# 32-row TensorE tiles for two block-diagonal attention products, with fillers and a memset placed anew, in a fused six-block kernel

## The chip, the cores and the metric

The kernel runs on one core of one Trainium2 chip. The metric is the device time of one execution in microseconds. A core has TensorE (PE; its weight loads are PEld), VectorE (DVE), ScalarE (ACT), GpSimd (POOL) and a queue engine for transfers (SP). Each engine runs its own list of instructions in order and waits on semaphores for the others.

## The reference

Six blocks follow one another on `x` (2 x 128 x 128): a cross-attention over 2048 context rows, a gated slot attention, a mixture of experts, a second cross-attention, a transformer layer, and a second mixture of experts. The change touches the second and the fifth.

```python
# gated slot attention: H = 8 heads, DK = 16, M = 64 slots
def step1(hk, t):
    q_t, k_t, s_t, g_t = t
    hk = hk * jnp.exp(g_t)[:, :, None, :] + k_t[..., :, None] * s_t[..., None, :]
    ok = jnp.einsum('bhk,bhkm->bhm', q_t, hk)
    return (hk, ok)
...
q = jax.nn.silu(x @ Wq).reshape(b, n, H, DK)
k = jax.nn.silu(x @ Wk).reshape(b, n, H, DK)
log_f = jax.nn.log_sigmoid(f).reshape(b, n, H, M)
s = 1.0 - jnp.exp(log_f)
...
# transformer layer: 16 heads of 8, softmax over the queries
scores = jnp.einsum('bthd,bshd->bhts', q, k) * softmax_scale
attention = jax.nn.softmax(scores, axis=-2)
post = jnp.einsum('bhts,bshd->bthd', attention, v)
```

## The kernel before

All is held in SBUF after the first loads; the two batches of 128 rows stand side by side. The order of work on each engine is written out by hand in one function for each engine, and every dependence is a semaphore (`st(name)`) or a numbered milestone (`reached`).

**Gated attention.** The recurrence is solved by halving: for each of 7 levels, a masked copy of the 128 x 128 matrix A^T of every head (queries times keys, `AT`, 16 matrices side by side) multiplies the decayed slots. A^T comes from one product for each batch: the keys (all 128 rows, 8 heads of 16) against the queries written out once for each head with the other heads' rows set to zero (`qblk`, 1024 columns for each batch, VectorE, L1718). TensorE does four such products of 512 columns (L1168), each of which shows as two records. VectorE copies A^T to SBUF in two halves (L1726, L1734); between them stands `lf`, the log of the forget gate (L1731), for which ScalarE runs a chain of functions with table loads (L723 to L736). TensorE then makes six decay products (L1180), ScalarE exponentiates them (L741), VectorE multiplies them with the slots (X, L1756), `masked_products` (L405) masks A^T for a turn, on VectorE or, in turns 1, 3 and 5, on GpSimd, and L1200 does 32 records of products for a turn, of which there are eight (seven levels and one more). Ahead of all this stands a LayerNorm: `ln` on GpSimd (L517), two scalings on VectorE (L1604), transposes (L928), a copy (L633), projections (L1144 to L1158). GpSimd's `am_clear` memset (L574) clears the second of the two buffers `AM` of the masked A^T; `qblk` lies in the first. After the LayerNorm VectorE converts the mask of a later attention (L1713, L1714).

**Last attention.** Scores of 16 heads of 8 are made in the same manner: `query_blocks` (L423) writes 4 heads' masked queries at a time, four such on VectorE and two on GpSimd, and ScalarE eight single heads (L880); eight score products of 512 columns follow on TensorE (`key_scores`, L1468). VectorE takes maxima over the queries (L2028) and subtracts them for half the heads (L2034, which signals `s_sub`), ScalarE exponentiates (L887 for eight heads at once, L892 one by one), VectorE sums and scales the values (L2041 to L2045), and L1484 multiplies. The banks that L1484 writes in strips are set to zero by ScalarE (L884).

`keep_busy` (L935) is a run of bf16 products of 512 columns whose results nobody reads, put where TensorE would wait; they are called fillers here.

## Time and profile before

| | us |
|---|---|
| median of 3 runs | 583.08 |
| the runs | 579.48, 583.08, 583.91 |
| profiled execution, whole time | 580.84 |
| its span, first to last instruction | 578.8 |
| TensorE busy | 512.8 (89%) |
| VectorE busy | 360.4 (62%) |
| ScalarE busy | 316.1 (55%) |
| GpSimd busy | 135.0 (23%) |

TensorE's share counts the fillers and the time in which a record is in the pipeline, so it is no measure of how full the engine is. The span is a row of stages with different limits; what a stage costs is read from its own rows.

### The profile page before, as it was taken

To read this page: it belongs to the slowest core of one execution; us is meant where nothing else is said; L and a number is where in the kernel's file an instruction comes from. 1 tells how busy PE (TensorE), PEld (TensorE's weight loads), DVE (VectorE), ACT (ScalarE), POOL (GpSimd) and SP (SyncE) were. 2 spreads that over 40 slices of the span, in tenths; PEclk is the share of its full clock that TensorE was granted. 3 is DMA by queue.
4 is the path that set the end of the run, shared out by engine and by line. 5 is a ranking of instruction groups with operands and counts; after the bars stand their busy time and mean duration, and the time that the engine had idled before them with its cause. 6 is when DMAs were issued, how large, how long until landed. Compare 5 with 4: busy or idle time off the path is not lost. (4 is left out here: it accounts for less than half of the span.)

```text
span 578.8 us, 11524 instructions
## 1 busy us (share of the span) xinstructions
PE 512.8 (89%) x4533; PEld 317.5 (55%) x4542; DVE 360.4 (62%) x889; ACT 316.1 (55%) x614; POOL 135.0 (23%) x129
## 2 busy tenths in 40 slices
PE   6878899999888999889899789999987999878897
PEld 2632444444543779585555346575543657525697
DVE  4747888888047578875866775536766554593411
ACT  4746887778628332621765644456864445073542
POOL 3401830000011121462555600006760000020000
PEclk9999999999999999987999999999998999999899
DMA  8454446200000000000000000000000000430000
GB/s 309 100 127 100 94 101 202 97 3 2 3 1 0 1 2 1 0 2 1 0 1 1 0 1 2 1 2 1 1 0 1 1 2 2 182 163 1 1 2 9
DMA packets 4369, 21.98 MB, mean 38 GB/s; under 512 B 1086, under 2 KB 1606, under 8 KB 3286
## 3 DMA queue, kind: packets, MB, share of 16 engines
q1 hardware_dynamic: 4156, 20.73, 12.0%
q8 instruction: 36, 0.59, 0.4%
q0 software_dynamic: 160, 0.52, 0.4%
q14 instruction: 17, 0.14, 0.1%
HBM read 14.30 MB, written 0.13 MB: 25 GB/s over the span
## 5 line engine op out<-in xcount | busy, mean ns | idle before, releaser
L1664 DVE CUSTOM_DVE_ANT_0 mask<-PS,maskq 128x512 bf16<-128x512 f32 x128 | 83.0, 688 | 23.2 <-PE PS L1017 19.4
L707 ACT ACTIVATE mask<-PS 128x512 f32<-128x512 f32 x128 | 74.3, 596 | 19.5 <-PE PS L1057 15.0
L597 POOL TENSOR_TENSOR tiny<-tiny,halves 128x8 f32<-128x8 f32 x34 | 55.6, 1636 | 93.0 <-DVE tiny L1824 92.9
L1947 DVE CUSTOM_DVE_ANT_0 R<-PS,mask 128x512 f32<-128x512 f32 (+1 forms) x60 | 33.8, 608 | 30.4 <-PE PS L1337 30.2
L1337 PE MATMUL PS<-R 64*128 64x512 f32 (+1 forms) x160 | 40.1, 586 | 4.3 <-DVE tiny L1947 4.1
L779 ACT ACTIVATE R<-PS 128x512 f32<-128x512 f32 x34 | 20.3, 597 | 38.2 <-PE PS L1254 36.5
L1073 PE MATMUL PS<-mask,R 128*9 128x128 f32 x1024 | 40.7, 274 | 0.0
L835 ACT ACTIVATE R<-R,tiny 128x2176 f32<-128x2176 f32 x12 | 25.2, 2103 | 24.6 <-DVE tiny L1954 24.6
L1364 PE MATMUL PS<-R 128*64 128x128 f32 x544 | 38.5, 280 | 0.1
L1364 PEld LDWEIGHTS PS<-R 128*64 128x64 f32 x544 | 28.9, 136 | 17.3 <-ACT R L831 7.9
L517 POOL TENSOR_TENSOR tiny<-tiny,halves 128x2 f32<-128x2 f32 x10 | 7.1, 710 | 126.5 <-DVE tiny L1579 126.5
L1254 PE MATMUL PS<-w,w_ctx 128*128 128x512 f32 x64 | 35.4, 635 | 0.0
L935 PE MATMUL PS<-c 128*128 128x512 bf16 x133 | 31.8, 379 | 3.7 <-ACT R L892 2.3
L1049 PE MATMUL PS<-R,c 64*64 64x512 bf16 x256 | 26.2, 399 | 9.1 <-ACT mask L707 8.0
L1823 DVE TENSOR_REDUCE tiny<-R 128x8 f32<-128x512 f32 x34 | 23.2, 684 | 17.3 <-ACT R L779 17.2
L1258 PE MATMUL PS<-w,w_ctx 128*128 128x512 f32 x64 | 33.6, 606 | 0.0
L1351 PE MATMUL PS<-c,R 128*128 128x128 f32 x204 | 30.0, 282 | 3.6 <-DVE R L1963 2.4
L831 ACT ACTIVATE R<-PS 128x512 f32<-128x512 f32 (+1 forms) x48 | 21.3, 485 | 20.5 <-PE PS L1351 20.2
L1200 PEld LDWEIGHTS PS<-R 128*128 128x128 f32 x256 | 29.1, 192 | 1.2 <-DVE R L405 1.2
L1200 PE MATMUL PS<-R 128*128 128x64 f32 x256 | 29.5, 274 | 0.4 <-DVE R L405 0.4
L1073 PEld LDWEIGHTS PS<-mask,R 128*9 128x9 f32 x1024 | 22.0, 90 | 13.7 <-ACT mask L707 10.1
L1245 PEld LDWEIGHTS PS<-c,R 128*128 128x128 f32 x136 | 16.6, 142 | 23.5 <-DVE R L1831 12.8
(330 smaller groups left out, 1012.9 us busy)
## 6 DMA issues: line engine op xcount, KB each, us to landing
R<-R SPq DMA_DIRECT2D x96, 64.0 KB
R<-in_w_dram SPq DMA_DIRECT2D x1, 4608.0 KB, 13.9
w<-in_w_dram SPq DMA_DIRECT2D x1, 2989.5 KB, 12.6
w_ctx<-in_ctxT_dram SPq DMA_DIRECT2D x4, 512.0 KB, 6.4
rows<-in_rows_dram SPq DMA_DIRECT2D x1, 996.0 KB, 11.3
c<-in_c_dram SPq DMA_DIRECT2D x1, 656.5 KB, 8.9
w<-in_c_dram SPq DMA_DIRECT2D x1, 576.0 KB, 9.2
R<-R POOLq DMA_DIRECT2D x2, 256.0 KB, 7.3
```

Source lines behind the costliest of these rows:

```text
L597: pool.tensor_tensor(rnk1[:, n % 2, :], ssk1[:, n % 2, :], halves[:, 0:8], ALU.pow).then_inc(st("krn"), 1)
L707: act.activation(PT0[:, i % 3, :], PS[:, P2_BANKS[i % 3], :], ACT.Exp).then_inc(st("exp0"), 1)
L935: pe.matmul(PS[:, bank, :], identb, c16[:, 0:512], start=True, stop=True, skip_group_check=True)
L1073: mm = pe.matmul(PS[32 * k:32 * k + 9, bank, j * P:(j + 1) * P], V9[:, b, 2 * cc + q, 4 * g + 2 * pp + j, :], PT0[:, i % 3, k * P:(k + 1) ...
L1200: mm = pe.matmul(PS[:, 2 * (i % 2) + g // HG, (g % HG) * M:(g % HG + 1) * M], AM[:, i % 2, g, :], src_x, start=True, stop=True, skip_group ...
L1254: pe.matmul(bank_of(K_BANKS, n), rows_c, W1("Wkv")[:, 0:INNER], start=True, stop=True)\
L1258: pe.matmul(bank_of(V_BANKS, n), rows_c, W1("Wkv")[:, INNER:2 * INNER], start=True, stop=True)\
L1337: mm = pe.matmul(PS[:, 2 * (u % 2) + j, 0:n], q1T[r, p, :], kT1[r, p, k * 512:k * 512 + n], start=True, stop=True, tile_position=(64 * j, 0))
L1351: mm = pe.transpose(PS[:, TURN_BANKS[i % 3], q * P:(q + 1) * P], SC[(2 * pair + j) % 6][:, c * P:(c + 1) * P], ident)
L1364: mm = pe.matmul(PS[64 * j:64 * j + 64, 5, p * S:(p + 1) * S], V1[:, c, h * HD1:(h + 1) * HD1], PT1[:, v % 2 * 2 + j, q * P:(q + 1) * P], ...
L1664: v.tensor_tensor_reduce(junk[:, i % 2, :], PS[:, P1_BANKS[i % 3], :], maskq[:, c * 512:(c + 1) * 512], 1.0, LOWEST, ALU.add, ALU.max, mx0 ...
L1947: v.tensor_tensor_reduce(SC[m % 6][:, k * 512:k * 512 + n], PS[:, 2 * (u % 2) + j, 0:n], mask1[:, pair // PAIRS1, k * 512:k * 512 + n], 1. ...
```

## The change

In the gated attention the queries are written out only twice (2 heads in each group of 32 rows, 256 columns for a batch), and A^T comes from eight products of 32 rows and 256 columns on four row tiles, each tile into a bank of its own. The value and gate projections move to bank 7. VectorE copies A^T for each batch, both ahead of `lf`; the masked product of turn 0 follows `lf` directly, ahead of the slots. Fifteen fillers into bank 7 stand behind the products. GpSimd's memset waits for the LayerNorm and clears all of `AM` but the masked queries: 3584 instead of 2048 elements a row. In the last attention the queries are written out four times (4 heads in each group of 32 rows) by one instruction for each batch, VectorE's and GpSimd's; the other four of their kind and ScalarE's eight go. Eight score products of 32 rows and 512 columns take the place of the eight of 128 rows. The two banks are set to zero by products with a zero weight (5 and 9 of them) instead of by ScalarE, and the fillers are 2 instead of 4 and 7 instead of 10.

```diff
@@ -117,14 +117,14 @@
            ("ln1g", 128), ("ln1b", 128), ("ln2g", 128), ("ln2b", 128), ("bps", 128)]
-CONST32 = [("ident", P), ("mean", P), ("centre", P), ("row01", 2), ("sec", LEVELS), ("seg", LEVELS * P), ("hb16", HG), ("hb8", HS)]
+CONST32 = [("ident", P), ("mean", P), ("centre", P), ("row01", 2), ("sec", LEVELS), ("seg", LEVELS * P), ("hb16", 2), ("hb8", 4)]
 CONST16 = [("identb", P), ("pick", (LEVELS + 1) * P)]
 
 MILESTONES = {
     "pe": ["q_psum", "f1_psum", "qk_psum", "f_psum", "v_psum", "gate_psum", "sT_psum", "ov_psum", "goT_psum", "go_out",
             "s_proj", "attn_out", "lin2", "gateT_psum", "gbias"],
     "pool": ["maskq", "mt_ready"],
-    "dve": ["c16", "q_split", "pv_clear", "o_zero", "v_ready", "gate_raw", "at_first", "lf_ready", "at_second", "gms", "go_ready",
+    "dve": ["c16", "q_split", "pv_clear", "o_zero", "v_ready", "gate_raw", "at_first", "at_second", "lf_ready", "gms", "go_ready",
             "kv_dead", "gates", "x_final"],
@@ -295,7 +295,7 @@
         g1 = a1.take(2 * B * S).rearrange("p (s n) -> p s n", s=2)
-        qblk = AM[:, 0]
+        qblk = AM[:, 0, 0:2 * B].rearrange("p (b j) t -> p b j t", b=B)
         a2 = Arena(R2)
@@ -340,7 +340,7 @@
         vs = a2.take(B * D).rearrange("p (b n) -> p b n", b=B)
-        qblks = a2.take(B * HS * S).rearrange("p (b h t) -> p b h t", b=B, h=HS)
+        qblks = a2.take(B * 4 * S).rearrange("p (b h t) -> p b h t", b=B, h=4)
         Ps = a2.take(B * HS * S).rearrange("p (b h t) -> p b h t", b=B, h=HS)
@@ -417,12 +417,10 @@
 
-        def query_blocks(engine, engine_name, b, u, q):
-
-            h = slice(8 * u + 4 * q, 8 * u + 4 * q + 4)
-            engine.tensor_tensor(qblks[:, b, h], qTs[:, b * S:(b + 1) * S].unsqueeze(1).broadcast_to([P, 4, S]),
-                                 hb8[:, h].unsqueeze(2).broadcast_to([P, 4, S]), ALU.mult)\
-                .then_inc(st(f"qblks_{engine_name}"), 1)
+        def query_blocks(engine, b):
+
+            engine.tensor_tensor(qblks[:, b], qTs[:, b * S:(b + 1) * S].unsqueeze(1).broadcast_to([P, 4, S]),
+                                 hb8.unsqueeze(2).broadcast_to([P, 4, S]), ALU.mult).then_inc(st(f"qblks_{b}"), 1)
 
@@ -571,7 +569,8 @@
             pool.wait_ge(st("pv_done"), ITEMS)
-            pool.memset(AM[:, 1], 0.0).then_inc(st("am_clear"), 1)
+            pool.wait_ge(ln_done, 2)
+            pool.memset(AM.rearrange("p s g t -> p (s g t)")[:, 2 * B * S:], 0.0).then_inc(st("am_clear"), 1)
             for i in POOL_TURNS:
@@ -620,8 +619,7 @@
             pool.wait_ge(st("qs_ready"), 1)
-            for q in range(2):
-                query_blocks(pool, "pool", 1, 1, q)
+            query_blocks(pool, 1)
             for k in range(7, 10):
@@ -876,12 +874,8 @@
             act.wait_ge(st("qs_ready"), 1)
-            for h in range(8):
-                act.activation(qblks[:, 1, h, :], qTs[:, S:2 * S], ACT.Identity, scale=hb8[:, h:h + 1])\
-                    .then_inc(st("qblks_act"), 1)
-
-            for b in range(B):
-                act.activation(PS[:, POST_BANKS[b], :], seg[:, 0:512], ACT.Copy, scale=0.0).then_inc(st("post_zero"), 1)
+
+
             for b in range(B):
@@ -1151,24 +1145,25 @@
             for b in range(B):
-                mm = pe.matmul(PS[:, 4, b * P:(b + 1) * P], xT[:, b * P:(b + 1) * P], W1("gv"), start=True, stop=True)
+                mm = pe.matmul(PS[:, 7, b * P:(b + 1) * P], xT[:, b * P:(b + 1) * P], W1("gv"), start=True, stop=True)
             mm.then_inc(mark("v_psum"), 1)
             pe.wait_ge(st("g1_ready"), 2)
             for b in range(B):
-                mm = pe.matmul(PS[:, 5, b * P:(b + 1) * P], g1[0:DK, 1, b * P:(b + 1) * P], wl[:, SLOTS:SLOTS + D],
+                mm = pe.matmul(PS[:, 7, 256 + b * P:256 + (b + 1) * P], g1[0:DK, 1, b * P:(b + 1) * P], wl[:, SLOTS:SLOTS + D],
                                start=True, stop=True)
             mm.then_inc(mark("gate_psum"), 1)
 
-            for b in range(B):
-                pe.wait_ge(st("qblk"), b + 1)
-                if b:
-                    reached(pe, "v_ready")
-                    reached(pe, "gate_raw")
-                for q in range(2):
-                    mm = pe.matmul(PS[:, 2 + 2 * b + q, :], kT[:, b * P:(b + 1) * P],
-                                   qblk.rearrange("p g t -> p (g t)")[:, b * 1024 + q * 512:b * 1024 + (q + 1) * 512],
-                                   start=True, stop=True)
-                mm.then_inc(st("a_psum"), 1)
+            pe.wait_ge(st("qblk"), 1)
+            for b in range(B):
+                for i in range(4):
+                    r = slice(32 * i, 32 * i + 32)
+                    mm = pe.matmul(PS[:, 2 + i, b * 256:(b + 1) * 256], kT[r, b * P:(b + 1) * P],
+                                   qblk[r, b].rearrange("p j t -> p (j t)"), start=True, stop=True, skip_group_check=True,
+                                   tile_position=(32 * i, 0))
+            mm.then_inc(st("a_psum"), 1)
+            reached(pe, "v_ready")
+            reached(pe, "gate_raw")
+            keep_busy(7, 15)
             reached(pe, "lf_ready")
@@ -1452,33 +1447,35 @@
 
+            def zero_bank(b, n):
+
+                for _ in range(n):
+                    pe.matmul(PS[:, POST_BANKS[b], :], mask1[:, 1, KEYS:KEYS1], c16[:, 0:512], start=True, stop=True,
+                              skip_group_check=True)
+
             def key_scores(b):
+                pe.wait_ge(st(f"qblks_{b}"), 1)
                 if b:
                     pe.wait_ge(st("vs_ready"), 1)
                 for u in range(2):
                     if 2 * b + u == 3:
+                        zero_bank(0, 5)
                         pe.wait_ge(st("s_sub"), 1)
                     for q in range(2):
-                        if b == 0:
-                            pe.wait_ge(st("qblks_dve"), 2 * u + q + 1)
-                        elif u == 0:
-                            pe.wait_ge(st("qblks_act"), 4 * (q + 1))
-                        else:
-                            pe.wait_ge(st("qblks_pool"), q + 1)
-                        mm = pe.matmul(PS[:, S_BANKS[2 * b + u] + q, :], kTs[:, b * P:(b + 1) * P],
-                                       qblks[:, b].rearrange("p h t -> p (h t)")[:, (2 * u + q) * 512:(2 * u + q + 1) * 512],
-                                       start=True, stop=True)
+                        r = slice(64 * u + 32 * q, 64 * u + 32 * q + 32)
+                        mm = pe.matmul(PS[:, S_BANKS[2 * b + u] + q, :], kTs[r, b * P:(b + 1) * P],
+                                       qblks[r, b].rearrange("p h t -> p (h t)"), start=True, stop=True,
+                                       tile_position=(64 * u + 32 * q, 0))
                     mm.then_inc(st("s_psum"), 1)
 
-            keep_busy(2, 4)
+            keep_busy(2, 2)
             key_scores(0)
             key_scores(1)
+            zero_bank(1, 9)
             for b in range(B):
                 pe.wait_ge(st("s_exp"), 2)
-                keep_busy(3, 10 - 7 * b)
+                keep_busy(3, 7 - 4 * b)
                 pe.wait_ge(st("vn_ready"), b + 1)
-
-                pe.wait_ge(st("post_zero"), b + 1)
                 for h in range(HS):
@@ -1714,25 +1711,21 @@
             v.wait_ge(st("qk_ready"), 2)
-            for b in range(B):
-                v.tensor_tensor(qblk[:, b * HG:(b + 1) * HG, :],
-                                qT[:, b * S:(b + 1) * S].unsqueeze(1).broadcast_to([P, HG, S]),
-                                hb16.unsqueeze(2).broadcast_to([P, HG, S]), ALU.mult).then_inc(st("qblk"), 1)
-            reached(v, "v_psum")
-            v.tensor_copy(vv[:, :, :], PS[:, 4, 0:256].rearrange("p (b n) -> p b n", b=B)).then_inc(mark("v_ready"), 1)
+            v.tensor_tensor(qblk, qT.rearrange("p (b t) -> p b t", b=B).unsqueeze(2).broadcast_to([P, B, 2, S]),
+                            hb16.unsqueeze(1).unsqueeze(3).broadcast_to([P, B, 2, S]), ALU.mult).then_inc(st("qblk"), 1)
             reached(v, "gate_psum")
-            v.tensor_copy(sgate[:, :, :], PS[:, 5, 0:256].rearrange("p (b n) -> p b n", b=B)).then_inc(mark("gate_raw"), 1)
+            v.tensor_copy(vv[:, :, :], PS[:, 7, 0:256].rearrange("p (b n) -> p b n", b=B)).then_inc(mark("v_ready"), 1)
+            v.tensor_copy(sgate[:, :, :], PS[:, 7, 256:512].rearrange("p (b n) -> p b n", b=B)).then_inc(mark("gate_raw"), 1)
             v.wait_ge(st("a_psum"), 1)
-            v.tensor_copy(AT[:, 0:HG, :].rearrange("p g t -> p (g t)"), PS[:, 2:4, :].rearrange("p a n -> p (a n)"))\
-                .then_inc(mark("at_first"), 1)
+            for b in range(B):
+                v.tensor_copy(AT[:, b * HG:(b + 1) * HG, :].rearrange("p (i j) t -> p i (j t)", j=2),
+                              PS[:, 2:6, b * 256:(b + 1) * 256]).then_inc(mark("at_second" if b else "at_first"), 1)
             reached(v, "f_psum")
             v.wait_ge(st("lf_step"), 1)
             reached(v, "lf_ln")
             v.scalar_tensor_tensor(lf[:, :], PS[:, 0:2, :].rearrange("p a n -> p (a n)"), 0.0, fa[:, :], ALU.min,
                                    ALU.subtract).then_inc(mark("lf_ready"), 1)
-            v.wait_ge(st("a_psum"), 2)
-            v.tensor_copy(AT[:, HG:2 * HG, :].rearrange("p g t -> p (g t)"), PS[:, 4:6, :].rearrange("p a n -> p (a n)"))\
-                .then_inc(mark("at_second"), 1)
+            masked_products(v, 0)
             reached(v, "expf")
@@ -1757,7 +1750,7 @@
                     v.engine_nop().then_inc(st("x_ready"), 1)
-                if i not in POOL_TURNS:
+                if i and i not in POOL_TURNS:
                     masked_products(v, i)
@@ -2046,9 +2039,7 @@
 
-            for u in range(2):
-                for q in range(2):
-                    query_blocks(v, "dve", 0, u, q)
+            query_blocks(v, 0)
             step(v.tensor_tensor(vs[:, :, :], PS[:, 6, 0:256].rearrange("p (b n) -> p b n", b=B), rowb("ipbv"), ALU.add))
@@ -2105,8 +2096,8 @@
     pick[:, LEVELS, :] = np.eye(P)
-    hb16 = (p[:, None] // DK == np.arange(HG)[None]).astype(np.float32)
-    hb8 = (p[:, None] // HDS == np.arange(HS)[None]).astype(np.float32)
+    hb16 = (p[:, None] // DK % 2 == np.arange(2)[None]).astype(np.float32)
+    hb8 = (p[:, None] // HDS % 4 == np.arange(4)[None]).astype(np.float32)
     row01 = (p[:, None] % 16 // 8 == np.arange(2)[None]).astype(np.float32)
```

## Rows read from the trace of the kernel before

**Rows 1.** the page, granted TensorE clock over the span in 40 slices (tenths)

```profile
PEclk9999999999999999987999999999998999999899
```

**Rows 2.** stretches; PE, PEld, DVE, ACT, POOL busy us (instructions), clock, DMA share, GB/s

```profile
160.00:188.50 28.50, 23.93 (x121) 10.34 (x120) 17.34 (x25) 15.89 (x23) 5.07 (x3) 1.00 0.00 1
...
267.00:274.20 7.20, 7.20 (x19) 4.06 (x19) 3.14 (x8) 1.19 (x2) 2.51 (x1) 0.53 0.01 2
...
434.00:438.00 4.00, 3.32 (x10) 1.90 (x12) 0.77 (x4) 0.69 (x1) 0.00 (x0) 0.57 0.00 0
...
512.00:524.00 12.00, 9.19 (x86) 4.10 (x86) 10.10 (x12) 9.69 (x37) 0.00 (x0) 1.00 0.00 0
```

**Rows 3.** timeline, 166 to 173 us: start, duration (us), engine, line, operation [idle <-releaser]

```profile
166.15 3.40 PE L935 MATMUL PS<-c 128*128 128x512 bf16 x15
...
168.62 1.79 POOL L574 MEMSET R<- 128x2048 f32 x1
168.69 1.87 DVE L1604 TENSOR_SCALAR xn<-x,tiny 128x128 f32<-128x128 f32 x2 [0.91 <-POOL tiny L517]
...
170.62 0.44 PE L928 MATMUL PS<-c,xn 128*128 128x128 f32 x2 [1.07 <-DVE xn L1604]
170.67 2.23 DVE L1714 TENSOR_SCALAR mask<-R 128x4096 bf16<-128x4096 uint8 x1
```

**Rows 4.** timeline, 175 to 192 us, place A

```profile
175.31 2.36 DVE L1718 TENSOR_TENSOR R<-R,c 128x1024 f32<-128x1024 f32 x2 [2.41 <-ACT R L724]
...
176.75 3.70 PE L1168 MATMUL PS<-R 128*128 128x512 f32 x8
...
181.23 1.23 DVE L1731 SCALAR_TENSOR_TENSOR R<-PS,R 128x1024 f32<-128x1024 f32 x1 [1.24 <-ACT R L734]
...
182.51 5.62 PE L1180 MATMUL PS<-R,c 128*128 128x512 f32 x12 [2.06 <-DVE R L1731]
...
183.67 2.58 POOL L405 TENSOR_TENSOR R<-R,c 128x1024 f32<-128x1024 f32 x1 [13.26 <-DVE R L1734]
...
185.23 2.10 DVE L1756 TENSOR_TENSOR R<-R 128x1024 f32<-128x1024 f32 x1 [0.96 <-ACT R L741]
...
187.54 0.59 PE L1180 MATMUL PS<-R,c 128*128 128x512 f32 x1
188.52 3.79 PE L1200 MATMUL PS<-R 128*128 128x64 f32 x32 [0.39 <-DVE R L405]
```

**Rows 5.** timeline, 215 to 218 us, a memset beside a two-input VectorE product

```profile
215.95 1.80 POOL L579 MEMSET R<- 128x2048 f32 x1 [0.66 <-PE PS L1186]
216.40 1.23 DVE L1756 TENSOR_TENSOR R<-R 128x1024 f32<-128x1024 f32 x1
```

**Rows 6.** timeline of TensorE, row tiles (439 us) and column tiles (161 us)

```profile
439.31 1.13 PE L1337 MATMUL PS<-R 64*128 64x512 f32 x4 [0.49 <-DVE tiny L1947]
...
160.94 0.30 PE L1073 MATMUL PS<-mask,R 128*9 128x128 f32 x4
```

**Rows 7.** timeline, 503 to 515 us, place B

```profile
503.35 0.60 DVE L1604 TENSOR_SCALAR xn<-x,tiny 128x128 f32<-128x128 f32 x2 [0.81 <-POOL tiny L517]
...
507.12 0.69 DVE L423 TENSOR_TENSOR R<-R,c 128x512 f32<-128x512 f32 x1
507.17 1.55 POOL L423 TENSOR_TENSOR R<-R,c 128x512 f32<-128x512 f32 x1 [3.85 <-DVE R L2020]
507.94 1.06 PE L1468 MATMUL PS<-R 128*128 128x512 f32 x2
509.32 1.12 PE L1468 MATMUL PS<-R 128*128 128x512 f32 x2 [0.33 <-DVE R L423]
...
511.69 1.22 DVE L2028 TENSOR_REDUCE tiny<-PS 128x8 f32<-128x1024 f32 x1
...
514.20 1.06 ACT L887 ACTIVATE R<-R 128x1024 f32<-128x1024 f32 x1 [3.62 <-DVE R L2034]
```

More of the change, by code:

```diff
@@ L1716, in _ @@
             v.wait_ge(st("qk_ready"), 2)
[L1717 to L1727 removed]
+            v.tensor_tensor(qblk, qT.rearrange("p (b t) -> p b t", b=B).unsqueeze(2).broadcast_to([P, B, 2, S]),
+                            hb16.unsqueeze(1).unsqueeze(3).broadcast_to([P, B, 2, S]), ALU.mult).then_inc(st("qblk"), 1)
+            reached(v, "gate_psum")
+            v.tensor_copy(vv[:, :, :], PS[:, 7, 0:256].rearrange("p (b n) -> p b n", b=B)).then_inc(mark("v_ready"), 1)
+            v.tensor_copy(sgate[:, :, :], PS[:, 7, 256:512].rearrange("p (b n) -> p b n", b=B)).then_inc(mark("gate_raw"), 1)
+            v.wait_ge(st("a_psum"), 1)
+            for b in range(B):
+                v.tensor_copy(AT[:, b * HG:(b + 1) * HG, :].rearrange("p (i j) t -> p i (j t)", j=2),
+                              PS[:, 2:6, b * 256:(b + 1) * 256]).then_inc(mark("at_second" if b else "at_first"), 1)
             reached(v, "f_psum")
```

2 lines of the change are left out of this document (removed).

## The prediction

> **What bounds the kernel now.** I read the page first: the slices of the span with the granted clock [rows 1]. The chain that ended last is followed there for one instruction only, so the path is taken from the timeline, in the two places that the diff touches. There the reader is to ask of each row what ended the idle time in front of it. The stretches with their clock came next [rows 2], because fast and slow TensorE stretches are worth microseconds here.
>
> Place A is the gated attention, 166 to 189 us. The path is: LayerNorm rows (VectorE L1604), transposes, the small projections, ScalarE's chain to the log of the forget gate, lf (VectorE L1731), six decay products, and the first 32 level products (TensorE L1200). TensorE, VectorE and ScalarE each idle in turn, so it is a chain of latencies.
>
> Two waits stand out. L1604 starts at 168.69, 0.07 us after GpSimd's memset (L574, to 170.41), and takes 1.87 us [rows 3]; the same two instructions take 0.60 us later [rows 7]. And L1200 starts 0.39 us after TensorE's last decay has ended, held by the first masked product (VectorE L405) [rows 4].
>
> Place B is the last attention, 503 to 524 us. From 511.69 VectorE (L2028, L2034, ...) and from 514.20 ScalarE (L887, then sixteen exponentials) work nearly without a gap to the end of the softmax; before, they wait for the masked queries and the score products. So what counts is when the first L2028 starts [rows 7].
>
> **The change part by part. Place A, upstream.** The memset now waits for the second L1604. The pair then takes 0.60 instead of 1.87 us, ending near 169.3. TensorE's 15 fillers end at 169.55 with their pipeline tail [rows 3], so the transposes start near 169.4 instead of 170.62: **1.2 us**. All that follows on this chain hangs on the transposes and shifts by as much: the queries and keys that L1718 waits for come at 174.1 instead of 175.3, lf at 180.0 instead of 181.23.
>
> The memset also grows from 2048 to 3584 elements a row, 1.79 x 3584/2048 = 3.1 us, and lands beside the mask conversion L1714 (2.23 us) [rows 3]. What is queued behind it on GpSimd is the masked product for turn 1, needed much later. Whether it hurts VectorE: beside a memset of the same size a two-input product took its usual 1.23 us [rows 5], but L1604 stood still until the memset ended [rows 3]. L1714, like L1604, has one input. If it gets there first, nothing is lost. If the memset does, L1714 runs from 172.5 to 174.7 and the new masked query follows at 174.7 to 175.4 instead of 174.1 to 174.8. TensorE's stream does not come to the products before 175.5 anyway (176.75 less 1.2 [rows 4]). Cost 0 to 0.1 us; I take 0. The Trainium skill (SBUF — State Buffer, Who interferes with whom) has it that a VectorE instruction in a two-port mode, `tensor_scalar` among them, and a GpSimd instruction lock each other out for the whole instruction, whoever is first. By that rule the memset only changes its victim, and the sum is the one with the 0.1 us; L1604 agrees with it (1.87 against 0.60 us).
>
> **Place A, the products.** Two masked queries (2.36 us, to 177.67) become one of 512 elements, 0.69 us [rows 4, 7]. Four products over 128 rows (L1168, 8 records, 3.70 us; one alone takes 0.59, so they start every 0.44) become eight of 256 columns on four 32-row tiles. No row has 32-row tiles. Two 64-row tiles ran side by side: 4 records of 512 columns in 1.13 us [rows 6], where L1168's steps would give 3 x 0.44 + 0.59 = 1.9. Four column tiles did too: 4 records of 128 columns in 0.30 us [rows 6]. Four side by side give 0.44 x 2 + 0.2 = 1.1 us, in pairs 2, one by one 3.7. I take 1.1, as the four column tiles are nearest. The products then end near 176.7, the two copies to SBUF (1.23 us each, as L1731 takes for 1024 elements out of PSUM [rows 4]) run to 179.1, and lf is free to start at 180.0: 0.9 us of slack, which covers the pairs too. So the faster products themselves are worth nothing on the path; they make room.
>
> **What the room is used for.** The second copy (L1734) stood behind lf, which ended at 182.46, and GpSimd's product for turn 1 started only after it, 183.67, and lasted to 186.25; X (L1756) stood still beside it, 2.10 instead of 1.23 us; the masked product of turn 0 came after that [rows 4]. Now GpSimd starts at about 179.2 and ends by 181.8 (2.58 us). VectorE finishes lf at 181.2, does turn 0 (held by GpSimd to 181.8 at worst, done by 183), then the slots (under 1 us), then X when the second decay is exponentiated (185.23 less 1.2, 184.0), done by 185.3. The six decays end 1.2 us earlier than 188.13, at 186.9 with their tail, and L1200 follows at once. It gains the 1.2 us, the 0.39 us wait and 0.16 us of tail (0.59 of a record less its 0.43 step): **A is worth 1.75 us**. The 15 fillers at bank 7 (15 x 0.22, from the 3.40 us of [rows 3]) run from 176.7 to 180.0 and end ahead of lf's 181.2: cost 0 at full clock. The level loop behind goes at the pace of TensorE and ScalarE, and all of it shifts. Bounds of A: 0 below (one by one the copies run to 181.7, lf ends at 182.9, 0.45 us later than before, and the decays with it, which eats all but 0.1 us), 1.85 above.
>
> **Place B.** VectorE made four masked queries and GpSimd two; the first took 0.69 us, GpSimd's first 1.55 us, as each holds the other up, and VectorE reached L2028 at 511.69, though the first scores were ready at 510.44 (end of the second L1468 row) [rows 7]. Now VectorE makes one (507.12 to 507.81), the value rows follow to 508.2, and it waits for the scores. Their first record starts at 507.94 as before (two fillers fewer cost nothing, they ended before the query came); four tiles side by side need a second step of about 0.47 and a record's 0.59: 509.0. L2028 starts at 509.07 instead of 511.69: **B is worth 2.6 us**. One by one the first pair ends at 509.85: 1.75 us. These are the bounds, 1.7 to 2.7.
>
> What could be late next: GpSimd's query (508.7) is due after the first four products; the fourth scores wait for s_sub 1, as before, with five zeroing fillers in front (1.1 us) that end by 511.1, ahead of s_sub 1 at 511.6; nine more (1.95 us) end by 514.6, ahead of the exponentials (515.6). ScalarE loses eight masked queries and two zeroings, in front of a wait of 3.62 us [rows 7]: worth nothing by itself. So the chain from L2028 on keeps its length.
>
> **The sum.** 1.75 + 2.6 = 4.35 us off. Against the profiled execution, 580.84 us (span 578.8 and 2.0 around it): 576.5. That execution is 2.24 us below the median of the runs, 583.08, from which the sum would give 578.7. The four times of the kernel before lie between 579.48 and 583.91, and no row says where in that spread the next runs fall, so I take the middle, **577.6 us**.
>
> **The rivals.**
> 1. The tiles do not run side by side. For it: no 32-row row in the trace. Against it: both rows of 6. A falls to about 0, B to 1.75: 577.6 + 4.35 - 1.75 = 580.2 us.
> 2. The clock stretches fall elsewhere. TensorE was granted half speed (1.2 instead of 2.4 GHz) in places far from the change: 7.2 us at 0.53 and 4 us at 0.57 [rows 2], after thin or idle TensorE work. A shift of 1.75 us ahead of them can drop one: 4 x 0.43 = 1.7 to 7.2 x 0.47 = 3.4 us. Time 574.2 to 575.9. Nothing in the rows says which way it goes; a stretch more is as possible, and is in the range.
> 3. The clock falls in B. TensorE does the same scores in a quarter of the time and pauses more between 510 and 518. Against it: from 512 to 524 it was busy for 9.19 of 12 us only, with the clock at 1.00 [rows 2]. At half speed fillers and value products double, about 2.6 us, and eat B: 580.2 us.
> 4. Slower than before: the 15 fillers meet a half clock. It decides when one filler takes over (181.2 - 176.7)/15 = 0.30 us; at half clock it takes twice 0.22. The products then end near 177.7 and the fillers near 184.2 instead of 180.0, 1.7 us after the old start of the decays (182.51), and six decays of 4 x 0.44 instead of 0.94 us (5.62 / 6) add 4.9. Less the 0.55 us, A costs 6.05 instead of gaining 1.75: 577.6 + 7.8 = 585.4 us. Against it: clock 1.00 from 160 to 188.5 with 2.06 us of idle TensorE before the decays, which is now filled [rows 2, 4].
>
> **How the numbers follow.** Forecast 0.62, rivals 0.10, 0.14, 0.09, 0.05. The forecast's own range is half the spread of the before times, 2.2 us either way: 575.4 to 579.8. With rival 2 below and rivals 1 and 3 above it becomes 574.4 to 580.8. One per cent, about what a measurement of this kernel tells from no change, is 5.8 us: 577.25 and 588.9. The forecast lies close to the first; 0.4 of it, and nearly all of rival 2, fall below: 0.39 faster. Beyond 588.9 only rival 4 with more half clock: 0.02. The same: 0.59.
>
> **What would show it.** Right: L1604 near 0.6 us and transposes at 169.4; A^T records in fours within some 10 ns; second copy over before lf; no idle between the decays and L1200, which starts near 186.8; first L2028 2.6 us earlier against its LayerNorm; then constant shifts. Wrong: L1714 over 4 us with TensorE waiting for the masked query; tile records 0.2 to 0.4 us apart; X or turn 0 later than the decays; fillers still running at lf; a clock below 1.00 between 170 and 189 or 508 and 524.

## The result and the profile after

| | before | after |
|---|---|---|
| median of the runs, us | 583.56 (22 runs) | 579.07 (22 runs) |
| lowest and highest, us | 578.89, 586.79 | 573.52, 582.07 |
| profiled execution and its span, us | 580.84, 578.8 | 579.9, 577.9 |

The ratio is 0.9924, with a 95% interval of 0.9904 to 0.9945: 4.4 us less, within 1%. The forecast was 577.6 us, the range 574.4 to 580.8.

The two spans differ by only 0.9 us. So they can't be read against each other; the two places can. Place A is measured from the variance of the LayerNorm (VectorE, the record that GpSimd's `ln` waits for) to the first level product, place B from the scaled queries to the first value product. The timeline of the kernel before has these ends of the two intervals (columns: start, us, engine, line, operation, count, [idle <-releaser]; the other end of A is the last of [rows 4]):

```profile
167.61 0.17 DVE L1579 TENSOR_SCALAR tiny<-tiny 128x2 f32<-128x2 f32 x1
...
506.61 0.48 DVE L2020 TENSOR_SCALAR R<-PS,w 128x256 f32<-128x256 f32 x1 [1.79 <-PE PS L1450]
...
520.69 1.06 PE L1484 MATMUL PS<-R 128*8 128x128 f32 x32
```

A was 188.52 - 167.61 = 20.91 us, B 520.69 - 506.61 = 14.08 us. The timeline of the kernel after, place A:

```profile
173.19 0.17 DVE L1576 TENSOR_SCALAR tiny<-tiny 128x2 f32<-128x2 f32 x1
...
174.26 0.60 DVE L1601 TENSOR_SCALAR xn<-x,tiny 128x128 f32<-128x128 f32 x2 [0.91 <-POOL tiny L515]
...
174.92 2.23 DVE L1711 TENSOR_SCALAR mask<-R 128x4096 bf16<-128x4096 uint8 x1
174.96 0.40 PE L922 MATMUL PS<-c,xn 128*128 128x128 f32 x2
174.99 5.18 POOL L573 MEMSET R<- 128x3584 f32 x1 [0.76 <-DVE xn L1601]
...
180.75 0.49 PE L1160 MATMUL PS<-R 32*128 32x256 f32 x3
...
180.85 0.27 PE L1152 MATMUL PS<-wl,R 16*128 16x128 f32 x1
...
180.96 1.59 PE L1160 MATMUL PS<-R 32*128 32x256 f32 x13
...
182.49 4.49 PE L929 MATMUL PS<-c 128*128 128x512 bf16 x15
...
182.64 2.36 DVE L1721 COPY R<-PS 128x1024 f32<-128x1024 f32 x2 [0.72 <-PE PS L1160]
...
185.08 2.12 POOL L405 TENSOR_TENSOR R<-R,c 128x1024 f32<-128x1024 f32 x1 [4.90 <-DVE R L1721]
...
185.54 1.23 DVE L1726 SCALAR_TENSOR_TENSOR R<-PS,R 128x1024 f32<-128x1024 f32 x1 [0.54 <-ACT R L732]
186.68 1.59 DVE L405 TENSOR_TENSOR R<-R,c 128x1024 f32<-128x1024 f32 x1
...
186.82 5.61 PE L1175 MATMUL PS<-R,c 128*128 128x512 f32 x12
...
189.54 1.22 DVE L1749 TENSOR_TENSOR R<-R 128x1024 f32<-128x1024 f32 x1 [0.66 <-ACT R L739]
...
192.27 3.68 PE L1195 MATMUL PS<-R 128*128 128x64 f32 x32
```

A is 192.27 - 173.19 = 19.08 us, 1.83 less. The scalings take 0.60 us instead of the 1.87 of [rows 3]; the level products (L1195) follow the decays (L1175) without the 0.39 us wait of [rows 4]; X (L1749) takes 1.22 instead of 2.10 us. The same view, place B:

```profile
508.30 0.48 DVE L2013 TENSOR_SCALAR R<-PS,w 128x256 f32<-128x256 f32 x1 [1.79 <-PE PS L1445]
...
508.82 0.69 DVE L422 TENSOR_TENSOR R<-R,c 128x512 f32<-128x512 f32 x1
...
509.56 2.02 PE L1466 MATMUL PS<-R 32*128 32x512 f32 x12 [0.20 <-DVE R L422]
...
510.74 1.22 DVE L2021 TENSOR_REDUCE tiny<-PS 128x8 f32<-128x1024 f32 x1 [0.90 <-PE PS L1466]
...
513.31 1.06 ACT L881 ACTIVATE R<-R 128x1024 f32<-128x1024 f32 x1 [4.62 <-DVE R L2027]
...
519.74 1.06 PE L1481 MATMUL PS<-R 128*8 128x128 f32 x32 [0.71 <-DVE R L2038]
```

B is 519.74 - 508.30 = 11.44 us, 2.64 less. The first maxima come 2.44 us after the scaled queries instead of 511.69 - 506.61 = 5.08, and the chain behind them has kept its length (9.00 us both times). Together the two places gave 1.83 + 2.64 = 4.47 us; the medians differ by 4.49, but with an interval of 3.2 to 5.6 us, so that they agree this closely is luck.

Why the profiled spans hide most of this is in the page's clock line and in the busy time by stretch (columns as in [rows 2]), both of the kernel after:

```profile
PEclk9998999999898999998899999999999999999899
```

```profile
181.30:184.70 3.40, 3.40 (x19) 1.37 (x12) 2.68 (x4) 3.34 (x4) 0.00 (x0) 0.50 0.00 0
...
267.00:274.20 7.20, 7.20 (x36) 4.99 (x35) 3.14 (x8) 0.94 (x2) 1.08 (x1) 0.76 0.01 2
...
434.00:438.00 4.00, 1.87 (x10) 0.88 (x11) 1.91 (x5) 0.69 (x1) 0.99 (x1) 1.00 0.00 0
...
508.00:520.00 12.00, 9.13 (x53) 3.10 (x55) 10.56 (x13) 7.15 (x30) 1.55 (x1) 1.00 0.46 197
```

The stretches at half clock lie in part elsewhere than in [rows 1, 2]: the one at 434 is gone, that at 267 is shorter, and there are others near 41, 154, 181 and 284 us. Most of what the spans hide lies ahead of A, in work that the change leaves alone: A begins at 173.19 us instead of 167.61, 5.58 us later; between A and B it is 2.06 us less (316.03 against 318.09). The 10.2 us of half clock near 41 and 154, where the kernel before had none ahead of A, can cost at most half of that, 5.1 us; there, too, the first scores wait for a transfer (L1011, at 41.47 instead of 39.84). The mean clock of this execution was 0.979 against 0.984 before. Over the 22 runs of the kernel after, time and mean clock go together (from 573.52 us at 0.993 to 582.07 at 0.978); a line through them falls by 4.9 us for 0.01 of clock. The runs of the kernel before beside the experiments fall less steeply, by 1.5 us.

### The profile page after: what moved, and what is told of

The parts are those of the page before. It is cut to its first block and busy times, and to the rows that moved or that the text cites. A ratio compares the mean times of both kernels' runs of the same rounds, so it can differ in the third digit from the quotient of the medians.

```text
span 577.9 us, 11581 instructions
## 1 busy us (share of the span) xinstructions
PE 514.2 (89%) x4574; PEld 316.0 (55%) x4574; DVE 353.8 (61%) x885; ACT 313.3 (54%) x604; POOL 136.3 (24%) x128
## 5 line engine op out<-in xcount | busy, mean ns | idle before, releaser
L929 PE MATMUL PS<-c 128*128 128x512 bf16 x152 | 37.7, 393 | 1.8 <-ACT R L886 0.9
L1011 PE MATMUL PS<-R 51*128 51x512 bf16 x128 | 25.0, 388 | 6.3 <-DMA R<-R 4.7
L1195 PEld LDWEIGHTS PS<-R 128*128 128x128 f32 x256 | 29.2, 192 | 0.5 <-issue 0.5
L1195 PE MATMUL PS<-R 128*128 128x64 f32 x256 | 29.4, 274 | 0.0
```

Source lines behind the costliest of these rows:

```text
L929: pe.matmul(PS[:, bank, :], identb, c16[:, 0:512], start=True, stop=True, skip_group_check=True)
L1195: mm = pe.matmul(PS[:, 2 * (i % 2) + g // HG, (g % HG) * M:(g % HG + 1) * M], AM[:, i % 2, g, :], src_x, start=True, stop=True, skip_group ...
```

## The experiments

Each profiled execution gives both intervals. They repeat to 0.02 us wherever nothing in the place was changed and no half clock fell in it, while single times of one kernel scatter by 4 us to either side. So the intervals decide here, and times only where several runs stand behind them.

| run | A, us | B, us | median, us (runs) | before, us | ratio (95%) |
|---|---|---|---|---|---|
| before | 20.91 | 14.08 | | | |
| after | 19.08 | 11.44 | 579.07 (22) | 583.56 | 0.9924 (0.9904 to 0.9945) |
| A alone | 19.08 | 14.08 | 579.98 (6) | 583.32 | 0.9924 (0.9900 to 0.9947) |
| B alone | 20.91 | 11.44 | 579.69 (6) | 583.32 | 0.9937 (0.9917 to 0.9957) |
| memset moved alone | 19.96 | 14.08 | 581.22 (1) | 583.32 | |
| full rows in A | 19.46 | 11.44 | 571.11 (1) | 583.32 | |
| the same, timed | 19.46 | 11.44 | 579.96 (12) | 583.34 | 0.9935 (0.9906 to 0.9963) |
| memset early | 21.63 | 11.44 | 577.26 (1) | 583.34 | |
| no fillers in A | 21.46 | 11.44 | 579.25 (12) | 583.34 | 0.9934 (0.9903 to 0.9965) |
| 30 fillers, scores one by one | 22.21 | 23.20 | 590.43 (1) | 583.34 | |
| turn 0 late, ScalarE zeroes | 19.07 | 12.13 | 581.81 (1) | 582.52 | |
| tile order | 19.08 | 11.44 | 576.20 (1) | 582.52 | |
| wide values | 19.08 | 11.44 | 576.58 (5) | 582.52 | 0.9907 (0.9878 to 0.9935) |
| wide values and fillers | 19.08 | 11.43 | 577.23 (6) | 582.52 | 0.9914 (0.9890 to 0.9937) |

**A alone and B alone.** Each half of the change is put back in the kernel after. Of the first, the core of the edit:

```diff
-            query_blocks(pool, 1)
+            for q in range(2):
+                query_blocks(pool, "pool", 1, 1, q)
...
-                        mm = pe.matmul(PS[:, S_BANKS[2 * b + u] + q, :], kTs[r, b * P:(b + 1) * P],
-                                       qblks[r, b].rearrange("p h t -> p (h t)"), start=True, stop=True,
-                                       tile_position=(64 * u + 32 * q, 0))
+                        mm = pe.matmul(PS[:, S_BANKS[2 * b + u] + q, :], kTs[:, b * P:(b + 1) * P],
+                                       qblks[:, b].rearrange("p h t -> p (h t)")[:, (2 * u + q) * 512:(2 * u + q + 1) * 512],
+                                       start=True, stop=True)
```

> The changed kernel with the last attention put back as it was; only the gated attention's part is new. Interval A is taken from the LayerNorm's variance instruction (DVE TENSOR_SCALAR ahead of the GpSimd power) to the first level product on TensorE: 20.91 us before, 19.08 after. Interval B from the scaled queries (DVE TENSOR_SCALAR behind the three projections) to the first product with the values: 14.08 us before, 11.44 after. Theory (the two places add, nothing is given back between them): A 19.1, B 14.1, whole time 1.8 us below before, ratio 0.997. Rival (the gain of A is given back in the level loop): A 19.1, but no gain in the whole time; then the other half alone would have to carry all of 4.4 us.

The second puts back the memset, the masked queries, the products, the banks and the copies of A:

```diff
-            pool.wait_ge(ln_done, 2)
-            pool.memset(AM.rearrange("p s g t -> p (s g t)")[:, 2 * B * S:], 0.0).then_inc(st("am_clear"), 1)
+            pool.memset(AM[:, 1], 0.0).then_inc(st("am_clear"), 1)
...
-            masked_products(v, 0)
+            v.wait_ge(st("a_psum"), 2)
+            v.tensor_copy(AT[:, HG:2 * HG, :].rearrange("p g t -> p (g t)"), PS[:, 4:6, :].rearrange("p a n -> p (a n)"))\
+                .then_inc(mark("at_second"), 1)
```

> The changed kernel with the gated attention put back as it was; only the last attention's part is new. Intervals A and B as defined for the run with A alone. Theory: A 20.9, B 11.4, whole time 2.6 us below before, ratio 0.9955. Rival (part of B is given back behind it, in the feed-forward part): B 11.4 and a ratio of 0.998 or more.

The intervals come out whole: A 19.08 with B at 14.08, then A 20.91 with B at 11.44. The two gains are independent. The medians don't add up so: 3.3 and 3.6 us, 7.0 together, where both halves at once give 4.4. The six runs of A alone had a mean clock of 0.9835, the kernel before beside them 0.979. At 1.5 to 4.9 us for 0.01 that is 0.7 to 2.2 us, which fits the 1.5 us that A alone was too fast; with so few runs this is argued, not shown.

**The memset alone.** The kernel before, with one wait more:

```diff
             pool.wait_ge(st("pv_done"), ITEMS)
+            pool.wait_ge(ln_done, 2)
             pool.memset(AM[:, 1], 0.0).then_inc(st("am_clear"), 1)
```

> The kernel before with one line more: the memset, still 2048 elements a row, waits for the LayerNorm. Theory: the two scalings take 0.60 us instead of 1.87, interval A (from the LayerNorm's variance to the first level product) falls from 20.91 to 19.7 us, and the memset waits behind the mask conversion or beside it without cost. Rival 1 (the memset holds the mask conversion, and that the masked queries): A stays above 20.3. Rival 2 (the whole gain of A is the memset): A 19.1.

Timeline of this kernel:

```profile
171.44 0.17 DVE L1580 TENSOR_SCALAR tiny<-tiny 128x2 f32<-128x2 f32 x1
...
172.51 0.60 DVE L1605 TENSOR_SCALAR xn<-x,tiny 128x128 f32<-128x128 f32 x2 [0.91 <-POOL tiny L517]
...
173.17 2.23 DVE L1715 TENSOR_SCALAR mask<-R 128x4096 bf16<-128x4096 uint8 x1
173.21 0.40 PE L929 MATMUL PS<-c,xn 128*128 128x128 f32 x2
173.24 3.91 POOL L575 MEMSET R<- 128x2048 f32 x1 [0.76 <-DVE xn L1605]
...
179.48 5.17 PE L1169 MATMUL PS<-R 128*128 128x512 f32 x8
```

The transposes start 173.21 - 171.44 = 1.77 us after the variance instead of 3.01: the wait that the memset causes is worth 1.24 us. A gained only 0.95, as the old products met half clock here (5.17 us instead of 3.70), which made lf 0.3 us late. So the wait that the memset causes is two thirds of place A's 1.83 us; the whole interval shows half of it in this execution, and that the rest went to the half clock is read from this one trace.

**The memset early.** The kernel after, with its long memset ahead of the scalings again:

```diff
-            pool.wait_ge(ln_done, 2)
             pool.memset(AM.rearrange("p s g t -> p (s g t)")[:, 2 * B * S:], 0.0).then_inc(st("am_clear"), 1)
```

> The changed kernel with the memset of 3584 elements ahead of the LayerNorm's scalings again, as in the kernel before. Theory (a memset on GpSimd shuts out the scalings until it ends): it starts 1.0 us after the variance, lasts 3.0 to 3.1, the scalings end 4.2 us after the variance instead of 1.7, transposes at +4.25 instead of +1.78, interval A 21.5 us instead of 19.08. Rival (the scalings lose a fixed 1.3 us, whatever the memset's length): A 20.3.

Timeline of this kernel:

```profile
168.22 0.17 DVE L1575 TENSOR_SCALAR tiny<-tiny 128x2 f32<-128x2 f32 x1
...
169.23 3.07 POOL L572 MEMSET R<- 128x3584 f32 x1
169.30 3.15 DVE L1600 TENSOR_SCALAR xn<-x,tiny 128x128 f32<-128x128 f32 x2 [0.91 <-POOL tiny L515]
...
172.51 0.44 PE L921 MATMUL PS<-c,xn 128*128 128x128 f32 x2 [2.35 <-DVE xn L1600]
```

The memset ends at 172.30 and VectorE's two scalings at 172.45. They take as long as what is left of the memset, and 0.15 us more: 1.87 us with 1.72 left at 2048 elements, 3.15 with 3.00 left at 3584, against 0.60 without one. In the kernel after the roles are swapped, and GpSimd waits: L1711 ends at 177.15, and 180.17 - 177.15 = 3.02 us is the memset by itself. The Trainium skill (SBUF — State Buffer, Who interferes with whom) states an exclusive lock between GpSimd and a VectorE instruction in a two-port mode, which `tensor_scalar` can enter, for the whole instruction and for the first to issue; both orders in these traces agree.

**Full rows in A.** The kernel after, but A^T made by the old products of 128 rows, each batch copied as soon as its products are done, 8 fillers instead of 15, and the memset again of 2048 elements, still behind the LayerNorm:

```diff
-                for i in range(4):
-                    r = slice(32 * i, 32 * i + 32)
-                    mm = pe.matmul(PS[:, 2 + i, b * 256:(b + 1) * 256], kT[r, b * P:(b + 1) * P],
...
+                pe.wait_ge(st("qblk"), b + 1)
+                for q in range(2):
+                    mm = pe.matmul(PS[:, 2 + 2 * b + q, :], kT[:, b * P:(b + 1) * P],
...
+                mm.then_inc(st("a_psum"), 1)
...
-            keep_busy(7, 15)
+            keep_busy(7, 8)
```

> The changed kernel, but A^T again from four products over 128 rows with queries written out for all eight heads, in the new order (memset behind the LayerNorm, both copies ahead of lf, turn 0 ahead of the slots), with 8 fillers instead of 15. Theory (the tiles only make room): the second copy ends about 0.4 us after lf could start, so interval A is 19.45 us, 0.4 over the changed kernel's 19.08. Rival 1 (the faster products themselves are on the path): A grows by what the products save, 2.3 us or more, to 21.4. Rival 2 (they are worth nothing at all here): 19.1.

> The same kernel as in the look at A^T over 128 rows with 8 fillers, now timed, because its one time was 571.11 us although its intervals A (19.46) and B (11.44) say 0.38 us more than the changed kernel. Theory (the one time was a run in which few stretches of half clock fell): the median lies 4.1 us below before, ratio 0.993, and the single runs scatter over 8 us or so with their mean clock. Rival (fewer fillers or the wider products keep the clock up in the stages behind): median 574 or less, ratio 0.985 or less, mean clock 0.99 and over in most runs.

Timeline of the second execution:

```profile
179.26 3.70 PE L1159 MATMUL PS<-R 128*128 128x512 f32 x8
...
183.00 1.22 DVE L1722 COPY R<-PS 128x1024 f32<-128x1024 f32 x1 [0.49 <-PE PS L1159]
...
184.14 1.21 DVE L1728 SCALAR_TENSOR_TENSOR R<-PS,R 128x1024 f32<-128x1024 f32 x1
```

A is 19.46 both times. lf waits for the second copy and starts 12.74 us after the variance instead of 12.35, 0.39 us late; from the first decay to the first level product it takes 5.45 us as in the kernel after, against 6.01 before. So the new order without the tiles gains 0.56 us behind the decays and pays 0.39 for it ahead of lf, and the tiles are what pays that back.

The two executions of this one kernel took 571.11 and 579.96 us, and their pages' clock lines differ. First the one of 571.11:

```profile
PEclk9999999999999999998999999999999999999999
```

and the one of 579.96:

```profile
PEclk9999999999899999988999999999998999999999
```

Same instructions, same A and B, 8.9 us apart: ahead of its last 5 us the execution of 571.11 had 3.4 us of half clock in one stretch, the other 23.9 us in six. At most half of the difference, 10.2 us, can be lost by that. But it is not the only cause. In the first block, far ahead of A, the first score products wait for a transfer. Timeline of TensorE, first in the execution of 571.11, then in the other:

```profile
38.40 0.39 PE L1011 MATMUL PS<-R 51*128 51x512 bf16 x2 [1.93 <-DMA R<-R]
```

```profile
41.23 0.61 PE L1011 MATMUL PS<-R 51*128 51x512 bf16 x2 [4.11 <-DMA R<-R]
```

That is 2.83 us of the 8.9, ahead of the second execution's first half clock, which began at 41.2, at the end of this pause.

**No fillers in A.**

```diff
             reached(pe, "gate_raw")
-            keep_busy(7, 15)
             reached(pe, "lf_ready")
```

> The changed kernel without the 15 fillers behind the A^T products, 9 us behind the LayerNorm's variance, so that TensorE is idle there for some 4 us. Theory (they cost nothing and, with the clock at full speed, bring nothing): interval A 19.08 us, whole time as the changed kernel, ratio 0.9924. Rival (the pause brings the clock down in the decays or the level loop): a half clock stretch within 10 us behind the pause in this trace, A above 20, ratio 0.996 or more.

Timeline of this kernel, and its busy time by stretch behind the pause:

```profile
180.03 7.91 PE L1174 MATMUL PS<-R,c 128*128 128x512 f32 x12 [4.92 <-DVE R L1725]
```

```profile
178.10:184.90 6.80, 4.87 (x6) 2.11 (x7) 3.43 (x4) 3.95 (x5) 1.65 (x1) 0.50 0.00 0
```

TensorE idles for 4.92 us, the clock falls within the pause, and the decays take 7.91 instead of 5.61 us: A loses 2.4 us, 2.3 of it in the decays. The whole time can't be told from that of the kernel after. So the fillers do what they stand for in this execution, and the 12 runs do not show that it matters.

**Thirty fillers, and scores one by one.** Two edits that lie 330 us apart and are read from their own intervals:

```diff
-            keep_busy(7, 15)
+            keep_busy(7, 30)
...
+                        if q == 0:
+                            mm.then_inc(st("s_tile"), 1)
+                            pe.wait_ge(st("s_tile"), 2 * b + u + 1)
                     mm.then_inc(st("s_psum"), 1)
+                    pe.wait_ge(st("s_psum"), 2 * b + u + 1)
```

> Two edits in places that do not meet: 30 fillers instead of 15 behind the A^T products, and in the last attention every score product waits until the one before it is done. Theory: the fillers end 15.8 us after the variance, 2.2 us behind lf, so interval A is 21.2 us instead of 19.08. The scores one by one need 2.2 us for the first pair instead of 1.1, so the first maxima start 3.5 us after the scaled queries instead of 2.44, and as the third pair comes late too, interval B is 13.9 us instead of 11.44. Rival for B (the gain came from the fewer masked queries on VectorE alone): first maxima at 2.5, B 11.5.

Timeline of TensorE in this kernel, and its busy time by stretch:

```profile
179.32 7.45 PE L929 MATMUL PS<-c 128*128 128x512 bf16 x30
...
509.25 10.38 PE L1466 MATMUL PS<-R 32*128 32x512 f32 x12 [0.20 <-DVE R L422]
```

```profile
177.60:181.00 3.40, 3.40 (x21) 1.64 (x18) 2.28 (x4) 3.34 (x4) 0.00 (x0) 0.50 0.00 0
...
512.10:529.20 17.10, 16.75 (x25) 4.12 (x24) 8.51 (x10) 6.79 (x29) 0.00 (x0) 0.50 0.07 31
```

Here the fillers are too many: they run to 186.77 and hold the decays, which start 16.87 us after the variance instead of 13.63, part of it by half clock. In B the first maxima come 3.60 us after the scaled queries instead of 2.44, so tiles side by side are worth 1.16 us there. Even one by one they come 1.48 us earlier than in the kernel before (5.08), where VectorE wrote four masked queries. What was not expected is B itself, 23.20 us instead of 13.9: the clock fell to half at 512.1, while the scores ran one by one, and stayed there for 17.1 us, which can cost half of that, 8.6 us.

**Turn 0 back behind the slots, and the banks zeroed by ScalarE.**

```diff
+            for b in range(B):
+                act.activation(PS[:, POST_BANKS[b], :], seg[:, 0:512], ACT.Copy, scale=0.0).then_inc(st("post_zero"), 1)
...
-                        zero_bank(0, 5)
...
-            zero_bank(1, 9)
...
-            masked_products(v, 0)
...
-                if i and i not in POOL_TURNS:
+                if i not in POOL_TURNS:
```

> The changed kernel with two orders put back: the masked product of turn 0 stands again in the loop, behind the slots and X, and ScalarE zeroes the two banks of the value products instead of TensorE. Theory (the second copy ahead of lf, which lets GpSimd start early, is what ends the wait of the first level product; the place of turn 0 is not; and ScalarE has idle time for the zeroing): X and turn 0 end 18.7 us after the variance, 0.3 us ahead of the level products, so intervals A 19.08 and B 11.44 stay. Rival 1 (the place of turn 0 makes the gain): A 19.5. Rival 2 (the zeroing on ScalarE delays its exponentials): B 12.0 or more.

A stays at 19.07: where turn 0 stands is worth nothing. So of the new order, by exclusion, it is the second copy ahead of lf that counts, which lets GpSimd's product end before X. In B ScalarE's first exponentials start 4.95 us after the scaled queries (5.02 in the kernel after), so its zeroing delays nothing, yet B is 0.69 us longer. Timeline of TensorE and busy time by stretch:

```profile
518.90 1.03 PE L929 MATMUL PS<-c 128*128 128x512 bf16 x2 [2.93 <-ACT R L886]
```

```profile
516.40:523.20 6.80, 4.08 (x30) 1.79 (x35) 6.35 (x9) 6.78 (x33) 0.00 (x0) 0.50 0.01 2
```

Without the zeroing products TensorE idles for 2.93 us, from 515.97 on, and here the clock fell at 516.4: the products that set the banks to zero also stand as fillers in B. It is one execution; that the clock would always fall there is not shown.

**Tile order.** The two loops over the tile products exchanged, so that both products of one tile stand next to each other:

```diff
-            for b in range(B):
-                for i in range(4):
+            for i in range(4):
+                for b in range(B):
```

> The changed kernel with the two loops of the A^T products exchanged: the two batches of a tile follow one another, instead of four different tiles. Theory (TensorE starts products in order, so a tile's second product holds up the next tile): the eight products take 2.7 us instead of 1.1 to 1.2, the copies end 0.6 us after lf could start, interval A 19.7 us. Rival (the order does not matter, as the tiles find their work by themselves): A 19.08, first and last record as far apart as in the changed kernel.

Timeline of this kernel:

```profile
178.16 1.16 PE L1160 MATMUL PS<-R 32*128 32x256 f32 x16
```

The sixteen records start in four groups of four: 178.156 to .188, .376 to .508, .591 to .724, .806 to .940. They end 1.16 us after the first start, all at full clock; in the program order of the change, at full clock (A alone), it was 1.24 us. So exchanging the loops cost nothing. A first group within 32 ns fits one record of each of the four tiles, side by side even where the two products of one tile stand together; the records do not name their tile.

**Wide values, with and without fillers.** The stretch at 267 us of [rows 2] begins during the 16 products of 16 columns that end the gated attention (in the kernel before, 264.54 to 269.04). Here they move 128 columns each (the other columns' results are not read); the second kernel also has seven fillers after the second level of the products that come before; its edit is not shown:

```diff
+            reached(pe, "sgate")
...
-                mm = pe.matmul(PS[:, 0, g * DK:(g + 1) * DK], Bt[:, g, :], vv[:, g // HG, (g % HG) * DK:(g % HG + 1) * DK],
+                at = vv_at + g * DK
+                mm = pe.matmul(PS[:, 0, g * DK:g * DK + P], Bt[:, g, :], R1[:, at:at + P],
```

> The changed kernel with one edit far behind the change: the sixteen last products of the gated attention, which move 16 columns each, move 128, the useful 16 first; the next product overwrites the rest. In all ten traces so far a half clock stretch of 3.4 or 6.8 us begins during or just behind these thin products, and the key projections behind them run at half speed. Theory (the thin products bring the clock down): no stretch within 12 us from their start, from the first level product to the scaled queries 314 to 315 us instead of 316 to 318, median 2 to 3 us below the changed kernel, ratio to before 0.987 to 0.989. Rival (the pauses of 1 to 2 us ahead of them do it): the stretch stays, ratio 0.9924.

> As the run with wide value products, with 7 fillers more in the pause of 1.9 us after the second level of the paired products, 15 us ahead of them, where six of ten traces have a half clock stretch of 3.4 us. Theory (pauses bring the clock down there): that stretch gone too, another 0.5 to 1 us, ratio 0.986. Rival (the fillers are late or the stretch is not on the path): as the run with wide products alone.

Timeline of TensorE in the first:

```profile
268.30 3.84 PE L1234 MATMUL PS<-R 128*128 128x128 f32 x32 [1.02 <-DVE R L1797]
...
278.67 0.69 PE L1269 MATMUL PS<-c,R 128*128 128x128 f32 x2 [3.00 <-DVE R L1840]
...
280.85 1.91 PE L1252 MATMUL PS<-w,w_ctx 128*128 128x512 f32 x2
```

The products take about as long with 128 columns as with 16 (3.84 us against 3.89 in the kernel after). The half clock has not gone; it starts at 278.5 instead, at the end of a pause of 3.00 us. From the first level product to the scaled queries this execution took 318.45 us, where 314 to 315 were expected. So the thin products are not shown to be the cause. With the fillers a stretch of 3.4 us is left, at 276.6; the one at 254.6 that the first kernel had is not there, but nor is it in the kernel after. (Five, not six, of the ten traces ahead of these had one there, near 250 to 253 us.) Both intervals overlap that of the change (0.9904 to 0.9945), so no gain over it is shown.

## Why the prediction came out as it did

The direction, the class (within 1%, given 0.59) and the range held; the forecast lies 1.5 us below the median.

- **Memset, 1.2 us forecast:** 1.24 measured, alone and in the whole change. How the memset itself ran was not as forecast: 3.1 us long, beside the mask conversion. It took 5.18 us, as the conversion got there first, took its usual 2.23 us and held it up. The cost on the path was 0, as chosen; the other order, with its 0.1 us, did not occur.
- **Wait and tail, 0.39 + 0.16 us:** from the first decay to the first level product 6.01 became 5.45, so 0.56. GpSimd's turn 1 took 2.12 us, not 2.58. That is not for want of X beside it: in the memset-early kernel turn 0, like X a product of two inputs, stood beside it (2.22 us instead of 1.22), and GpSimd took 2.13. Before, a `tensor_scalar` of VectorE (L1737, 183.58 to 184.27) had begun 0.09 us ahead of it; that this held it up fits the memset's case but was not tried. Turn 0 took 0.37 us more than alone beside GpSimd's end and was ready at 188.27, long before the decays ended. A in all: 1.75 forecast, 1.83 measured.
- **Four tiles, 1.1 us:** 1.24 at full clock (A alone), 1.80 in the kernel after, where half clock fell on them. Rival 1 fell. "Worth nothing on the path; they make room" was mis-sized: against 128-row products in the same new order they are worth 0.38 us of A, so this term, put at nothing, was wrong by that much. The forecast priced the alternative with both copies waiting for the last product; with a copy for each batch the second one is what lf waits for.
- **Fifteen fillers, cost 0:** the decays follow lf at once. But the profiled execution met half clock from 181.3, and the fillers took 4.49 us, 0.30 each, which is the very price at which rival 4 was to begin; with their tail they ended at 186.98, and the decays started at 186.82. So two of the forecast's signs of being wrong, a clock below 1.00 in the place and fillers still running at lf, were there. They cost nothing: the decays started 0.05 us behind lf's end (186.77), as in A alone. The forecast had the fillers end 1.2 us ahead of lf; that this margin was just enough for the half clock is luck. Thirty of them do cost. That their absence can cost the decays 2.3 us, the forecast didn't say.
- **Place B, 2.6 us:** 2.64 measured; the first maxima came 2.44 us after the scaled queries, forecast 509.07 - 506.61 = 2.46. ScalarE's removed work was worth nothing, as forecast: its wait ahead of the first exponentials grew from 3.62 to 4.62 us, and its zeroing put back did not delay them (its eight masked queries were not tried by themselves). Rival 3 did not occur (clock 1.00 from 508 to 520), but two experiments with a thinner TensorE did meet it.
- **The step that failed is the starting time.** "I take the middle" set out from 577.6 + 4.35 = 581.95 us, between a profiled execution and a median of three; the median of 22 is 583.56. The sum of 4.35 was 0.1 short, the start 1.6 us too low. No row of the time told this beforehand; the range took it up.
- **Rival 2 was wrongly put.** It took the half-clock stretches as given for a kernel, so that a shift of 1.75 us might drop one. The places do recur in the 14 traces: all have a stretch that begins between 263 and 279 us, ten one between 39 and 42, seven one between 249 and 255, eight one between 434 and 446. But which of them occur differs from one execution to the next of the same instructions (one stretch against six). With the wait for the first transfer they are scatter in every time, some 4 us to either side, and not one outcome among others.

## What to carry to other kernels

Where single runs scatter by more than the change is worth, cut the trace at two instructions that depend on nothing but the changed place and compare the length between them: here that gave each part to 0.02 us, while six runs each made the parts sum to 7.0 instead of 4.4 us. Look for a memset on GpSimd that begins just before a short `tensor_scalar` of VectorE on the path; one wait took 1.24 us off. A faster group of products is worth what the next wait leaves of it (0.38 of the 2.5 us saved in A), and fewer instructions on TensorE may need fillers in their place: single traces show a loss without them (2.4 us of A), twelve timed runs do not.

## What the runs showed of the hardware that was not expected

- **Order on TensorE.** In the kernel after, records of three tile products (L1160) start at 180.75, ahead of the last record of the gate products (L1152, 180.85), which stand before them in the program. The Trainium skill (TensorE: Matmul & The Clock Gate, Part 3, The mechanism) has matmuls start strictly in program order. These records show another order across row tiles. That record is the second of its product, whose first came at 180.74, so they do not show it for whole products; for those the exchanged loop speaks (first four starts within 32 ns), though the records do not name their tile.
- **The clock and thin work.** The clock fell to 0.50 in pauses of TensorE where work was taken away (3.0 us into the 4.92 us of idle before the decays, 0.4 us into the 2.93 us without the zeroing products). It also fell at 512.1 with the scores one by one, TensorE busy for 2.78 of the 3.10 us before, and at 181.3 in the kernel after, busy for 5.30 of the 5.30 us before and for 3.40 of 3.40 us in the stretch itself; in A alone the same products ran at 1.00. How busy the engine was just before does not settle, in these traces, where the clock falls.
- **Columns for nothing.** Sixteen products (32 records) with 128 rows of weights took 3.84 us at 128 columns each and 3.89 at 16 (L1231 of the kernel after, from 266.58; its last 0.4 us fell on half clock). At full clock the first 28 records started within 3.12 and 3.04 us.
